# A cross-attention and FFN kernel: split weights of the first group kept in DRAM and read back, two buffers for squared keys, another order of context splits and norms

## The diff under test

In the first group the weights are loaded raw and split as before; then the split halves (high and low, side by side in one tensor) are stored to four DRAM buffers. In the second to fourth group no weight is split: both halves are read back from DRAM straight into the tensors that TensorE reads, as soon as the tensor's last matmul is done. All these transfers are issued by SyncE, in the order of its program. Besides, the squared keys get two buffers instead of one; the context splits are put one to a unit (the first group has one of them moved ahead of unit 0); and the layer norms of the next group use three buffers for x and are ordered differently over units 10 to 12.

```diff
+FRESH = [n for n, item in enumerate(ITEMS) if item[1] < NQUAD]
+FRESH_PLACE = {n: k for k, n in enumerate(FRESH)}
+
+
+def stored_before(n):
+
+    return len([m for m in FRESH if m <= n and m % 2 == n % 2])
+
+
+def reloaded_before(n):
+
+    return len([m for m in range(n % 2, n + 1, 2) if m not in FRESH_PLACE])
...
-    return b // GB * 2 * GB + ({"T": (0, 1, 3, 5), "N": (2, 4, 6, 7)}[kind])[b % GB]
+    return b // GB * 2 * GB + ({"T": (0, 1, 2, 5), "N": (3, 4, 6, 7)}[kind])[b % GB]
 
 
 def ctx_splits(u):
 
     g, v = u // GU, u % GU
-    last = [("T", 3)] if v == 0 else [("N", 2)] if v == 1 else [("N", 3)] if v == 2 else []
-    jobs = [(kind, g * GB + b) for kind, b in last]
-    if u == 0:
-        jobs = [("T", 2), ("N", 1)] + jobs
+    if v < 3:
+        return [((("N", 1), ("T", 3), ("N", 3))[v][0], g * GB + (1, 3, 3)[v])]
     if g + 1 < NG and v >= GU - GB:
-        ahead = ((("T", 0),), (("T", 1),), (("N", 0),), (("T", 2), ("N", 1)))[v - (GU - GB)]
-        jobs += [(kind, (g + 1) * GB + b) for kind, b in ahead]
-    return jobs
+        kind, b = (("T", 0), ("T", 1), ("T", 2), ("N", 0))[v - (GU - GB)]
+        return [(kind, (g + 1) * GB + b)]
+    return []
...
 def early_splits(u):
 
     quad, i = u // GB, u % GB
     wanted = ((("q", quad + 1, 0),), (("q", quad + 1, 1),), (("c", quad - 1, 1),), (("c", quad - 1, 3),))[i]
-    return [PLACE[w] for w in wanted if w in PLACE]
+    return [PLACE[w] for w in wanted if w in PLACE and w[1] < NQUAD]
...
+def used_in(u):
+
+    quad, i = u // GB, u % GB
+    wanted = ((("q", quad + 1, 0),), (("c", quad - 1, 0), ("q", quad + 1, 1)),
+              (("q", quad + 1, 2), ("c", quad - 1, 1), ("c", quad - 1, 2)), (("q", quad + 1, 3), ("c", quad - 1, 3)))[i]
     return [PLACE[w] for w in wanted if w in PLACE]
 
 
 def value_splits(u):
 
     quad, i = u // GB, u % GB
+    if quad >= NQUAD:
+        return []
...
+        def halves(stack, name, n):
+            both = tensor(stack, name, [P, 2 * n], F32R)
+            return both, (both[:, 0:n], both[:, n:2 * n])
+
+        def norm_buffer(kind, b):
+            return xb[b % GB % 3 if kind == 1 else b % 2]
...
-            k_sq = tensor(a, "k_sq", [KP, QH * HD])
+            k_sq = [tensor(a, f"k_sq{i}", [KP, QH * HD]) for i in range(2)]
...
-                    if i == 0:
+                    if i == 0 and u < GU:
                         e.wait_ge(S["wkh"], u // GB + 1)
                         e.wait_ge(S["wkl"], u // GB + 1)
+                    elif i == 0:
+                        e.wait_ge(S["d_kl"], 16 * (u // GB - NQUAD + 1))
...
+            def weight_there(n):
+                if n in FRESH_PLACE:
+                    e.wait_ge(S["hwh"], FRESH_PLACE[n] + 1)
+                    e.wait_ge(S["hwl"], FRESH_PLACE[n] + 1)
+                else:
+                    e.wait_ge(S[f"d_hl{n % 2}"], 16 * reloaded_before(n))
...
                 attend(u, 1)
+                if norm1_at(u, 1) is not None:
+                    e.wait_ge(S["xn1"], norm1_at(u, 1) + 1)
+                    e.wait_ge(S["xl"], norm1_at(u, 0) + 1)
+                    norm_transposed(norm1_at(u, 1), 1, 5)
 
                 if u + 1 < UNITS:
...
             def square_keys(u, t):
                 e.wait_ge(S["k"], 3 * u + t + 1)
-                if u > 0 or t > 0:
-                    e.wait_ge(S["kss"], 3 * u + t)
-                e.activation(k_sq[:, :], bank[t][0:KP, :], ACT.Square).then_inc(S["ksq"], 1)
+                n = 3 * u + t
+                if n > 1:
+                    e.wait_ge(S["kss"], n - 1)
+                e.activation(k_sq[n % 2][:, :], bank[t][0:KP, :], ACT.Square).then_inc(S["ksq"], 1)
...
-                    if i == 2:
+                    if i == 2 and quad + 1 < NQUAD:
                         e.wait_ge(S["k"], 3 * (4 * quad + 4))
                         e.wait_ge(S["d_wk"], 16 * (quad + 2))
-                        hi(wk[0][:, :, :], wk_raw[:, :, :], "wkh")
+                        e.wait_ge(S["d_ks"], 16 * (quad + 1))
+                        hi(wk[0], wk_raw[:, :, :], "wkh")
...
                 attended(u, 1)
+                if norm1_at(u, 1) is not None:
+                    norm_hi(norm1_at(u, 1), 5)
...
-                    ln1_moments(coming + v - 10)
+                    ln1_moments(coming + (0, 1, 3)[v - 10])
...
-                if g + 1 < NG and v == 12:
-                    ln1_moments(coming + 3)
+                if g + 1 < NG and v == 11:
+                    ln1_moments(coming + 2)
...
-                    ln1_normalise(coming + 3)
+                if norm1_at(u, 1) is not None:
+                    ln1_lo(norm1_at(u, 1), 5)
...
-                if norm1_at(u, 1) is not None:
-                    ln1_lo(norm1_at(u, 1), 5)
+                if g + 1 < NG and v == 11:
+                    ln1_normalise(coming + 2)
...
             def split_head(n):
-                e.wait_ge(S[f"d_hw{n % 2}"], 16 * (n // 2 + 1))
+                k = FRESH_PLACE[n]
+                e.wait_ge(S[f"d_hw{k % 2}"], 16 * (k // 2 + 1))
                 if n >= 2:
                     kind, quad, m = ITEMS[n - 2]
                     e.wait_ge(S["q" if kind == "q" else "out"], 4 * quad + m + 1)
+                    e.wait_ge(S[f"d_hs{n % 2}"], 16 * stored_before(n - 2))
                 wh, wl = head_w[n % 2]
-                raw = head_raw[n % 2]
+                raw = head_raw[k % 2]
                 e.tensor_scalar(wh[:, :], raw[:, :], 1.0, 1.0, ALU.mult, ALU.mult).then_inc(S["hwh"], 1)
-                e.wait_ge(S["hwh"], n + 1)
+                e.wait_ge(S["hwh"], k + 1)
                 e.tensor_tensor(wl[:, :], raw[:, :], wh[:, :].bitcast(F32), ALU.subtract).then_inc(S["hwl"], 1)
 
             def split_wv(n):
...
             split_ctx("T", 1)
+            split_ctx("T", 2)
             for h in range(2, QH):
                 query_squares_lo(0, h - 2)
...
                 for n in early_splits(u):
                     split_head(n)
+                if v == 2:
+                    split_ctx("N", g * GB + 2)
...
-            split_head(PLACE["c", NQ - 1, 1])
             decode_lo(1)
...
             def load_x(b):
-                if b > 1:
-                    e.wait_ge(S["nT1"], b - 1)
+                if b % GB == 3:
+                    e.wait_ge(S["nT1"], b - 2)
+                elif b >= GB:
+                    e.wait_ge(S["nT1"], b // GB * GB)
                 if b >= 2 * GB:
                     e.wait_ge(S["nT2"], (b // GB - 1) * GB)
-                load(xb[b % 2][:, :], d["x"][b], f"d_x{b % 2}")
+                load(norm_buffer(1, b)[:, :], d["x"][b], f"d_x{b % GB % 3}")
...
+            def store_wk(quad):
+                e.wait_ge(S["wkh"], quad + 1)
+                e.wait_ge(S["wkl"], quad + 1)
+                load(d["sk"][quad], wk_both[:, :].bitcast(F32), "d_ks")
+
+            def reload_wk(quad):
+                e.wait_ge(S["k"], 3 * 4 * quad)
+                e.wait_ge(S["d_ks"], 16 * NQUAD)
+                load(wk_both[:, :].bitcast(F32), d["sk"][quad % NQUAD], "d_kl")
+
+            def load_head(k):
...
+            def store_head(n):
                 kind, quad, m = ITEMS[n]
-                part = quad % NQUAD
-                if n >= 2:
-                    e.wait_ge(S["hwl"], n - 1)
-                into = head_raw[n % 2][:, :].rearrange("p (c n) -> p c n", c=DC)
-                if kind == "q":
-                    load(into, d["Wq"][:, cols(part * QH + m, HD)].rearrange("(c p) n -> p c n", p=P), f"d_hw{n % 2}")
-                else:
-                    load(into, d["Wo"][cols(part, QH * HD), cols(m, P)].rearrange("(h p) n -> p h n", p=P), f"d_hw{n % 2}")
+                e.wait_ge(S["hwh"], FRESH_PLACE[n] + 1)
+                e.wait_ge(S["hwl"], FRESH_PLACE[n] + 1)
+                load(d["sq" if kind == "q" else "so"][quad * QH + m], head_both[n % 2][:, :].bitcast(F32), f"d_hs{n % 2}")
+
+            def reload_head(n):
+                kind, quad, m = ITEMS[n]
+                was, of, which = ITEMS[n - 2]
+                first = PLACE[kind, quad % NQUAD, m]
+                e.wait_ge(S["q" if was == "q" else "out"], 4 * of + which + 1)
+                if n - 2 in FRESH_PLACE:
+                    e.wait_ge(S[f"d_hs{n % 2}"], 16 * stored_before(n - 2))
+                e.wait_ge(S[f"d_hs{first % 2}"], 16 * stored_before(first))
+                load(head_both[n % 2][:, :].bitcast(F32), d["sq" if kind == "q" else "so"][quad % NQUAD * QH + m], f"d_hl{n % 2}")
...
+            def store_wv(n):
+                e.wait_ge(S["wvh"], n + 1)
+                e.wait_ge(S["wvl"], n + 1)
+                load(d["sv"][n], wv_both[n % QH][:, :].bitcast(F32), f"d_vs{n % QH}")
+
+            def reload_wv(n):
+                h = n % QH
+                e.wait_ge(S["o"], n - QH + 1)
+                e.wait_ge(S[f"d_vs{h}"], 16 * NQUAD)
+                load(wv_both[h][:, :].bitcast(F32), d["sv"][n % HEADS], f"d_vl{h}")
...
+            load_ctx("T", 1)
             load_x(3)
```

(119 more changed lines are left out.)

29 lines of the change are left out of this document (9 added, 20 removed).

## What the kernel has to compute

```python
# x (16, 100, 512), ctx (16, 361, 256); Wq (512, 2048), Wk, Wv (256, 2048), Wo (2048, 512); 16 heads of 128
h = layernorm(x)
q = rmsnorm((h @ Wq).reshape(B, 100, 16, 128), gq)
k = rmsnorm((ctx @ Wk).reshape(B, 361, 16, 128), gk)
v = (ctx @ Wv).reshape(B, 361, 16, 128)
attn = softmax(einsum('bqhd,bkhd->bhqk', q, k) / sqrt(128))
x = x + einsum('bhqk,bkhd->bqhd', attn, v).reshape(B, 100, 2048) @ Wo
h = layernorm(x).reshape(1600, 512)
gate, up = h @ Wg.T, h @ Wu.T          # 4096 wide; Wg, Wu, Wd are 4-bit codes times block scales
x = x + ((gelu_tanh(gate) * up) @ Wd.T).reshape(16, 100, 512)
```

## The kernel as it stood

| what | before |
| --- | --- |
| median of 3 runs (lowest to highest) | 2238.47 us (2230.86 to 2238.49) |
| the profiled execution's own time, and its span | 2234.32 us, 2232.4 us |
| TensorE matmul (PE) busy | 2073.3 us, 93% |
| VectorE (DVE) busy | 1621.5 us, 73% |
| GpSimd (POOL) busy | 1186.9 us, 53% |
| ScalarE (ACT) busy | 1034.0 us, 46% |
| DMA moved, mean rate | 112.47 MB, 50 GB/s |
| landing of one load: head_raw (256 KB), wk_raw (512 KB), ctx_raw from in_ctxT | 2.7 us, 4.0 us, 2.9 us |

### One profiled run, no edit

How to read it: one execution, slowest core, us unless ns; L and a number is a source line. 1 busy time by engine, 2 the same in 40 slices (tenths; PEclk the granted TensorE clock), 3 DMA queues, 4 the chain that set the end, 5 groups by cost and what they waited for, 6 DMA issues and landing times. The chain is left out here.

```text
span 2232.4 us, 34221 instructions
## 1 busy us (share of the span) xinstructions
PE 2073.3 (93%) x11840; PEld 1981.1 (89%) x11840; DVE 1621.5 (73%) x3320; ACT 1034.0 (46%) x2230; POOL 1186.9 (53%) x1342
## 2 busy tenths in 40 slices
PE   5799988999988999998999976899999999999999
PEld 5689887898887989887889966899999999999999
DVE  4587776777776777776777776677777777777774
ACT  3355544554544555544545542444444444444442
POOL 5566656755656755566655543344444444444441
PEclk9799999999999999999999987999999999999999
DMA  3111211112212212212211124200001000100001
GB/s 113 41 48 50 63 52 59 62 52 58 72 40 70 61 47 66 62 47 65 65 43 51 32 67 124 94 29 29 29 29 37 31 29 29 35 33 29 11 1 59
DMA packets 132330, 112.47 MB, mean 50 GB/s; under 512 B 14192, under 2 KB 112128, under 8 KB 132160
## 3 DMA queue, kind: packets, MB, share of 16 engines
q1 hardware_dynamic: 132160, 110.29, 16.0%
HBM read 100.43 MB, written 9.83 MB: 49 GB/s over the span
## 5 line engine op out<-in xcount | busy, mean ns | idle before, releaser
L612 ACT ACTIVATE work<-psum,stats,q_rstd 100x361 f32<-100x361 f32 x256 | 164.0, 650 | 218.9 <-DVE stats L842 218.9
L752 DVE TENSOR_TENSOR kaT_lo<-psum,kaT_hi 128x488 fp32r<-128x488 f32 (+2 forms) x384 | 215.8, 612 | 22.6 <-ACT kaT_hi L566 22.1
L1250 POOL TENSOR_TENSOR inter_lo<-act,inter_hi 128x400 fp32r<-128x400 f32 x128 | 135.5, 1059 | 165.0 <-ACT inter_hi L566 165.0
L834 DVE TENSOR_REDUCE stats<-psum 100x2 f32<-100x722 f32 x128 | 115.7, 904 | 133.4 <-PE psum L280 133.4
L566 ACT CAST inter_hi<-act 128x400 fp32r<-128x400 f32 x128 | 67.5, 527 | 294.6 <-DVE act L1064 294.6
L1081 POOL TENSOR_TENSOR k_ss<-k_ss,power 122x4 f32<-122x4 f32 x192 | 194.1, 1011 | 16.0
L566 ACT CAST kaT_hi<-psum 128x488 fp32r<-128x488 f32 (+2 forms) x384 | 178.8, 540 | 30.1 <-PE psum L310 29.1
L1053 DVE TENSOR_TENSOR sq<-psum,sq 128x400 f32<-128x400 f32 x128 | 73.4, 574 | 163.6 <-ACT sq L731 161.7
L803 DVE TENSOR_REDUCE k_ss<-k_sq 122x4 f32<-122x512 f32 x192 | 131.2, 683 | 82.6 <-ACT k_sq L572 82.6
L572 ACT ACTIVATE k_sq<-psum 122x512 f32<-122x512 f32 x192 | 114.9, 599 | 164.3 <-DVE k_ss L803 150.9
L244 PE MATMUL psum<-inter_hi,down_hi 128*128 128x400 f32 x512 | 175.8, 343 | 7.0 <-ACT x2T L582 7.0
(11 more groups left out here) (138 smaller groups left out, 6375.3 us busy)
## 6 DMA issues: line engine op xcount, KB each, us to landing
head_raw<-in_Wq SPq DMA_DIRECT2D x64, 256.0 KB, 2.7
head_raw<-in_Wo SPq DMA_DIRECT2D x64, 256.0 KB, 2.7
wk_raw<-in_Wk SPq DMA_DIRECT2D x16, 512.0 KB, 4.0
wv_raw<-in_Wv SPq DMA_DIRECT2D x64, 128.0 KB, 2.2
ctx_raw<-in_ctxT SPq DMA_DIRECT2D x16, 361.0 KB, 2.9
gate_packed<-in_gate_packed SPq DMA_DIRECT2D x16, 256.0 KB
gate_scale<-in_gate_scales SPq DMA_DIRECT2D x16, 256.0 KB
up_packed<-in_up_packed SPq DMA_DIRECT2D x16, 256.0 KB
```

Of the source, the lines that this page charges most:

```text
L612: e.activation(attn[h][:, 0:SKV], bank[3 + h][0:SQ, 0:SKV], ACT.Exp, bias=st[:, h:h + 1], scale=rq[:, i * QH + h:i * QH + h + 1], accum_ou ...
L752: e.tensor_tensor(dst, src, high.bitcast(F32), ALU.subtract).then_inc(S[sem], 1)
L834: e.tensor_reduce(st[:, 2 * p:2 * p + 2], scored(p), AX_X, ALU.max, negate=True).then_inc(S["mx"], 1)
L1250: e.tensor_tensor(il[:, :], gact[z][:, :], ih[:, :].bitcast(F32), ALU.subtract).then_inc(S["il"], 1)
```

## Measured

The kernel now needs 3.6% less time.

The kernel became faster, by far more than forecast: 2154.39 us median (2152.79 to 2157.94) against 2238.44 us, ratio 0.9635 with a 95% interval of 0.961 to 0.9659.

The account below looks back on a forecast made before the run. The prediction took TensorE to bound the attention stage. Its terms, -20 - 5 - 9 - 5 + 5 + 1 = -33 us from about 2236, gave 2203 us, range 2178 to 2231.

Parts of the forecast that it names:

- the waits for head weights: Attention stage: TensorE's waits for a split head weight go, 5 us saved.
- The second buffer takes 9 us off TensorE's 19.6 us of waits for the low halves of attention: Attention stage: two squared-key buffers end ScalarE and VectorE alternating, VectorE reaches the low halves sooner, 9 us saved.
- Most of GpSimd's low halves go, but it was not full, so this alone earns nothing: GpSimd: most of its 147.1 us of low halves go, counted as no gain by itself.
- GpSimd is late at the group boundary because of two context splits and two value-weight splits; 20 of 22.1 us go: Three group boundaries: TensorE waits for the residual add behind VectorE's wait for GpSimd's query root; 20 us saved.
- The start costs 5 us: Kernel start: a further context split ahead of the query squares, its landing and split cost some 5 us.
- the last read-backs 1: The last two read-backs and late landings cost perhaps 1 us.
- The spread norms give 5 us: Next group's layer norms, spread over units: about 5 us saved.
- At most some 74 us of idle time can come back between 90 and 1250 us: Attention stage: TensorE is busy 1085.7 of 1160 us, so at most some 74 us can be saved there.
- the saving is a sum of TensorE's waits: Attention stage: the matmuls are untouched, so only TensorE's waits can be saved.

## Afterwards

### Why the prediction was wrong

The direction was right, the size was not: 33 us were forecast and 84 us came. The largest cause is the second buffer for squared keys: with it alone the kernel took 2197.75 us against 2237.22 us, 39.5 us less, where 9 us had been put down. The read-back of the weights alone gave 28.1 us (2209.1 us), where 5 us had been put down for the waits for head weights and nothing for the rest; the context splits alone gave 10.9 us (2226.29 us), the norms alone 8.1 us (2228.04 us). These are the parts taken alone. That they add up to nearly the whole is partly luck, as in single places they give more or less together than alone; what the second buffer is worth inside the whole change was not measured. Everything but the read-back gave 60.9 us (2176.35 us).

1. **The second buffer takes 9 us off TensorE's 19.6 us of waits for the low halves of attention.** The mechanism was right, the size was the main miss. ScalarE's squares and VectorE's sums alternated through one buffer, with 0.72 us of idle time twice a unit; with two buffers VectorE reached the low halves 1.41 us sooner in the unit that was looked at. As TensorE's waits there were 1.2 us at the longest, nearly every one disappears, not half of them: 17.1 of 19.6 us, and 4.3 us at the values' low halves. Nor is a short wait worth only its listed idle time. TensorE's idle time in the units fell by 22.5 us while the units became 35.7 us shorter; 10.2 us less at the lower clock level account for about 5 of the rest (an estimate, at half speed). About 8 us are spread over many units, and their cause is not shown. One unit without any lower clock became 1.01 us shorter on 0.78 us of listed idle time.

2. **Most of GpSimd's low halves go, but it was not full, so this alone earns nothing.** Wrong: the read-back that takes them away gave 28.1 us alone. GpSimd had spare time, but its splits lengthen VectorE's instructions that run beside them. In one fourth unit an instruction of 0.16 us took 1.09 us and one of 0.41 us took 1.26 us, each ending within 0.21 us of the end of a split; with the read-back alone the same instructions took 0.16 and 0.41 us. So the units at the end of a group's first and last quad, where TensorE waits for VectorE, became 13.7 us shorter in all with the read-back alone. Another 10.2 us came in the units where TensorE had waited for a head weight: 5.2 us of listed waits had been taken off for these, and behind each stood 3.4 us at the lower clock level, which doubled them. The Trainium skill, page "SBUF — State Buffer", section "Who interferes with whom", says that a VectorE instruction with two SBUF inputs contends with a GpSimd instruction that reads SBUF, that one in a two-port mode contends with GpSimd too, and that in the latter case the later one "fully blocks" for the whole of the other instruction. The trace agrees on the blocking: all 52 lengthened instructions of 100x2, which have two SBUF inputs, end within 0.02 us of the end of a GpSimd instruction, and reductions from PSUM stayed at 0.90 us beside splits. In which mode the lengthened instructions of 100x361 run, no run here shows.

3. **GpSimd is late at the group boundary because of two context splits and two value-weight splits; 20 of 22.1 us go.** The wait went, but the reason was half wrong. With all weight splits gone from the later groups, and the context splits left in place, TensorE's wait there was 25.4 us in 3. GpSimd stood idle there, waiting for the second context to land in the one raw buffer that the first had just left: 7.6 us at a boundary before, up to 12.3 us in that run. One context split to a unit removes it, with the weight splits still in place: the three boundary units became 27.9 us shorter by that alone, and 30.7 us with everything but the read-back. And 20 us were too few: in the changed kernel too these three units became 30.7 us shorter, since a wait of 7.2 us made a unit of 18.4 us take 28.5, the rest being matmuls at 1.2 GHz.

4. **A new wait was not foreseen.** A context split put ahead of the query squares in the third unit of each group waits for its own landing, up to 12.6 us, while the squares behind it are ready; TensorE waits 23.2 us in 4, and the third units of the later groups became 25.2 us longer. So the context splits alone earned 10.9 us, although their boundary units were 27.9 us shorter. With the squares put ahead of the split the kernel took 2146.34 us: two of the four units lost the wait; in the two others SyncE's ordered queue took over, since a context load that waits for the split stands ahead of the read-back of an output weight (6.5 us). What a kernel with both orders mended would take was not tried.

5. **The start costs 5 us, the last read-backs 1.** Wrong in sign for the start. With the context splits alone unit 0 began 4.0 us later, as feared, but the second unit fell from 30.7 to 19.8 us, because two splits and the landings they waited for had left unit 0. In the changed kernel unit 0 begins 1.8 us later, and the first three units are 9.1 us shorter. TensorE's wait for the last read-backs is 0.8 us.

6. **The spread norms give 5 us.** Close for the norms alone, 8.1 us. But the units in which the next group's norms end became 19.1 us shorter in the whole change and only 5.1 us with the norms alone: the parts help each other there, and the prediction has no term for that.

7. **At most some 74 us of idle time can come back between 90 and 1250 us, and the saving is a sum of TensorE's waits.** That stretch was taken for the whole. The first two units, which lie mostly before it, gave 16.9 of the 81.1 us by which the 63 units became shorter. And idle time was not all that could come back: TensorE's busy time fell from 2073.3 to 2052.1 us with the same 11840 matmuls. Matmuls at the lower clock level count as busy: in the 63 units the busy time at that level fell from 51.8 to 22.4 us, which at half speed is about 15 us (an estimate) of the 26.2 us by which the busy time fell there. Where the rest comes from is not shown.

### What to carry to other kernels

- Where the bounding engine waits often and briefly for one other engine, a gain on that engine's path that is longer than the longest of these waits can remove nearly all of them (here 1.41 us against 1.2 us, and 17.1 of 19.6 us went), so count the whole row and not half of it; and look at that engine's timeline for idle gaps that come back in every iteration.
- An engine with spare time is not free: compare the durations of the same instruction in busy and quiet stretches before calling its work hidden.
- When work is moved in an ordered program, ask what stands behind the moved step and for which landing it will wait; a wait taken out at one place can come back two units later in the same queue, or in the next one.
- When parts of a change are timed one by one, compare them place by place too: a sum that fits can hide places where they overlap and others where they help each other.

### What the runs showed that was not expected

- A VectorE instruction on 100x2 elements took 1.09 us beside a GpSimd split and 0.16 us without one: the length was set by what was left of the split.
- A TensorE wait of 7.2 us cost 10.1 us: the boundary unit took 28.52 us with a mean granted clock of 0.82, and 18.38 us without the wait, at 1.00.
- Taking the weight splits away made GpSimd's wait for the context landing longer (12.3 us instead of 7.6 us at one boundary). Of the 4.7 us, 3.0 us are a later issue, as the context load stood in SyncE's queue behind the read-back of a head weight that waited for TensorE. The other 1.7 us are a longer way from issue to split (9.2 instead of 7.5 us), in a unit with a DMA share of 0.26 instead of 0.19; what made it longer was not separated.
